# Graph network layer: four buffers for gathered sums and results, and an earlier second message product in the second phase

## The edit

Gathered sums get four buffers (the two of before and the two halves of dense work buffers that are free in the second phase) and so do results. GpSimd gathers up to four groups ahead of the last finished addition and scatters in iteration i the results of group i-7, where it was i-5. TensorE computes p_z for group i-2 ahead of the transposes of x1 of group i-1, where it was last in the iteration; ScalarE takes the silu of p_z ahead of the square of p_o and the copy of p_t. A wait on the dense stage's x1 stands before the first gather. The computation is the same.

```diff
--- before.py
+++ after.py
@@ -238,6 +238,8 @@
         efg = vd[0][:, 0:P]
         eft = vd[1][:, 0:P]
         sqo = sqv[:, 0:G * F]
+        pg = [xg[0][:, :, 0:F], xg[1][:, :, 0:F]] + [a[:, 0:G * F].rearrange("p (g f) -> p g f", g=G) for a in zd]
+        res = [a[:, :, :] for a in sm] + [a[:, P:P + G * F].rearrange("p (g f) -> p g f", g=G) for a in vd]
 
         p_t, p_x, p_w, p_z, p_s, p_d, p_e, p_o = (ps(n) for n in
                                                   ("p_t", "p_x", "p_w", "p_z", "p_s", "p_d", "p_e", "p_o"))
@@ -267,14 +269,14 @@
         a_run = sem("a_run"); a_sum_ps = sem("a_sum_ps"); a_sum = sem("a_sum")
         a_acc = [sem("a_acc0"), sem("a_acc1")]; a_lin = [sem("a_lin0"), sem("a_lin1")]; a_chain = sem("a_chain")
 
-        b_pl = [sem("b_pl0"), sem("b_pl1")]; b_pg = [sem("b_pg0"), sem("b_pg1")]
+        b_pl = [sem("b_pl0"), sem("b_pl1")]; b_pg = [sem(f"b_pg{k}") for k in range(4)]
         b_more = sem("b_more"); b_pl_ps = sem("b_pl_ps"); b_mores = sem("b_mores"); b_run = sem("b_run")
         b_sum_ps = sem("b_sum_ps"); b_v = sem("b_v"); b_sq = sem("b_sq"); b_var = sem("b_var"); b_var2 = sem("b_var2"); b_x1 = sem("b_x1")
         b_ef = sem("b_ef"); b_ef_ps = sem("b_ef_ps"); b_eft = sem("b_eft")
         b_xt_ps = sem("b_xt_ps"); b_xt = sem("b_xt"); b_h_ps = sem("b_h_ps"); b_h = sem("b_h")
         b_m_ps = sem("b_m_ps"); b_m = sem("b_m"); b_agg = sem("b_agg"); b_carry = sem("b_carry"); b_n_ps = sem("b_n_ps"); b_n = sem("b_n")
         b_o_ps = sem("b_o_ps"); b_sqo = sem("b_sqo"); b_out = sem("b_out")
-        b_sct = [sem("b_sct0"), sem("b_sct1")]; b_chain = sem("b_chain")
+        b_sct = [sem(f"b_sct{k}") for k in range(4)]; b_chain = sem("b_chain")
 
         def live(i):
 
@@ -492,20 +494,21 @@
             pool.wait_ge(a_acc[0], 16 * G * ((GROUPS + 1) // 2))
             pool.wait_ge(a_acc[1], 16 * G * (GROUPS // 2))
 
-            for i in range(GROUPS + 5):
-                q = i % 2
+            pool.wait_ge(x1d_set, CHUNKS)
+            for i in range(GROUPS + 7):
                 if i < GROUPS:
-                    wait(pool, b_v, i - 1)
+                    wait(pool, b_v, i - 3)
                     for j, t in enumerate(tiles(GROUPS - 1 - i)):
-                        gather(xg[q][:, j, 0:F], sums, dst_at[:, t:t + 1], b_pg[q])
-                if i == 2:
+                        gather(pg[i % 4][:, j, :], sums, dst_at[:, t:t + 1], b_pg[i % 4])
+                if i == 4:
                     pool.wait_ge(od_out, 16 * CHUNKS)
-                if i >= 5:
-                    wait(pool, b_out, i - 5 + 1)
-                    for j, t in enumerate(tiles(GROUPS - 1 - (i - 5))):
-                        scatter_some(out, out_at[:, t:t + 1], sm[1 - q][:, j, :], b_sct[1 - q])
-            pool.wait_ge(b_sct[0], 16 * G * ((GROUPS + 1) // 2))
-            pool.wait_ge(b_sct[1], 16 * G * (GROUPS // 2))
+                n = i - 7
+                if n >= 0:
+                    wait(pool, b_out, n + 1)
+                    for j, t in enumerate(tiles(GROUPS - 1 - n)):
+                        scatter_some(out, out_at[:, t:t + 1], res[n % 4][:, j, :], b_sct[n % 4])
+            for k in range(4):
+                pool.wait_ge(b_sct[k], 16 * G * len(range(k, GROUPS, 4)))
 
         @block.tensor
         def _(pe):
@@ -674,6 +677,10 @@
                     for j in range(G):
                         last_mm = tr(p_s[:, j * F:(j + 1) * F], run[q][:, j * P:(j + 1) * P], ident[0:F, 0:F])
                     last_mm.then_inc(b_sum_ps, 1)
+                if live(i - 2):
+                    wait(pe, b_h, i - 2 + 1)
+                    wait(pe, b_m, i - 2)
+                    mm(p_z[:, :], wt[:, 5, :], ht, start=True, stop=True).then_inc(b_m_ps, 1)
                 if live(i - 1):
                     wait(pe, b_x1, i)
                     wait(pe, b_xt, i - 1)
@@ -691,10 +698,6 @@
                         last_mm = mm(p_o[:, j * F:(j + 1) * F], xt[1 - q][:, j * P:(j + 1) * P], n2x[:, :], start=False,
                                      stop=j == G - 1)
                     last_mm.then_inc(b_o_ps, 1)
-                if live(i - 2):
-                    wait(pe, b_h, i - 2 + 1)
-                    wait(pe, b_m, i - 2)
-                    mm(p_z[:, :], wt[:, 5, :], ht, start=True, stop=True).then_inc(b_m_ps, 1)
 
             straight(GROUPS, body_a, 4)
             over_groups(pe, GROUPS, body_b, step=4, lag=B_LAG)
@@ -882,6 +885,10 @@
                 if live(i):
                     wait(act, b_ef_ps, i)
                     nc.scalar.copy(efg.rearrange("p (g f) -> p g f", g=G), edge[:, back(i), 0:EF]).then_inc(b_ef, 1)
+                if live(i - 2):
+                    wait(act, b_m_ps, i - 2 + 1)
+                    wait(act, b_agg, i - 2)
+                    A(mt, p_z[0:F, :], ACT.Silu, bias=be2_col[:, :]).then_inc(b_m, 1)
                 if live(i - 3):
                     wait(act, b_o_ps, i - 3 + 1)
                     wait(act, b_var2, i - 3)
@@ -890,10 +897,6 @@
                     wait(act, b_xt_ps, i)
                     wait(act, b_o_ps, i - 3 + 1)
                     nc.scalar.copy(xt[1 - q][:, :], p_t[:, :]).then_inc(b_xt, 1)
-                if live(i - 2):
-                    wait(act, b_m_ps, i - 2 + 1)
-                    wait(act, b_agg, i - 2)
-                    A(mt, p_z[0:F, :], ACT.Silu, bias=be2_col[:, :]).then_inc(b_m, 1)
 
             straight(GROUPS, body_a, 4)
             act.wait_ge(xd_in, 16 * CHUNKS)
@@ -1301,23 +1304,23 @@
                         0.0 if isinstance(i, int) and i == 0 else run[1 - q][:, 0:1], ALU.mult, ALU.add)\
                         .then_inc(b_run, 1)
                 if roots:
-                    for k in range(4, ROOT_STEPS):
-                        rsqrt_step(ch, k, NE)
+                    for n in range(4, ROOT_STEPS):
+                        rsqrt_step(ch, n, NE)
                     ch.need(ch.root)
                 if live(i - 1):
                     wait(dve, b_xt_ps, i - 1)
                     TT(halves(x1e), halves(wh[:, :, :]), bc(ry[:, 0:2 * G], F), ALU.mult).then_inc(b_x1, 1)
                 if live(i - 4):
-                    wait(dve, b_sct[q], (h - 2) * (16 * G))
-                    TT(sm[q][:, :, :], p_o[:, 0:G * F].rearrange("p (g f) -> p g f", f=F),
+                    wait(dve, b_sct[r], (k - 1) * (16 * G))
+                    TT(res[r], p_o[:, 0:G * F].rearrange("p (g f) -> p g f", f=F),
                        bc(ry[:, 2 * G:NE], F), ALU.mult).then_inc(b_out, 1)
                 if live(i):
                     wait(dve, b_x1, i)
                     wait(dve, b_sum_ps, i + 1)
                     TT(wh[:, :, F:2 * F], p_s[:, 0:G * F].rearrange("p (g f) -> p g f", f=F),
                        y_all[:, back(i), F:2 * F], ALU.add)
-                    wait(dve, b_pg[q], (h + 1) * (16 * G))
-                    TT(wh[:, :, 0:F], xg[q][:, :, 0:F], y_all[:, back(i), 0:F], ALU.add).then_inc(b_v, 1)
+                    wait(dve, b_pg[r], (k + 1) * (16 * G))
+                    TT(wh[:, :, 0:F], pg[r], y_all[:, back(i), 0:F], ALU.add).then_inc(b_v, 1)
 
             over_groups(dve, GROUPS, body_b, ch, B_STEPS, step=4, lag=B_LAG)
 
```

## The program it belongs to

```python
Wh = h @ W + b                                   # layer 0
sim = dot(Wh[row], Wh[col]) / max(norms, EPS)
prop = segment_sum((base * sim)[:, None] * Wh[col], row)   # positive and negative part
...
m_input = concatenate([x[row], x[col], edge_feat])         # layer 1
h = silu(m_input @ We1.T + be1)
m_ij = silu(h @ We2.T + be2)                     # the second message product
agg = segment_sum(m_ij, row, num_segments=N)
h2 = silu(concatenate([x, agg]) @ Wn1.T + bn1)
...                                              # h2 @ Wn2.T + bn2, residual, layer norm
```

## Where the time went without the edit

| what | value |
|---|---|
| profiled execution, its own time | 1644.58 us |
| its span in the profile | 1642.8 us |
| VectorE busy in the whole span | 1186.1 us (72%) |
| GpSimd busy in the whole span | 1184.2 us (72%) |
| TensorE busy in the whole span | 1123.3 us (68%) |
| ScalarE busy in the whole span | 739.6 us (45%) |
| window 1200 to 1300 us: TensorE, VectorE, ScalarE, GpSimd busy | 74.10, 68.16, 42.74, 75.43 us |
| granted TensorE clock in that window | 0.81 |
| first and last start of the square of wh (L877, 49 of them) | 1078.3 and 1596.3 us |

### Its profile

How to read it: one execution, slowest core, us unless ns; L and a number is a source line. 1 busy time by engine, 2 the same in 40 slices (tenths; PEclk the granted TensorE clock), 3 DMA queues, 4 the chain that set the end, 5 groups by cost and what they waited for, 6 DMA issues and landing times. The chain is left out here.

```text
span 1642.8 us, 32043 instructions
## 1 busy us (share of the span) xinstructions
PE 1123.3 (68%) x6462; PEld 852.4 (52%) x6462; DVE 1186.1 (72%) x4072; ACT 739.6 (45%) x1573; POOL 1184.2 (72%) x1190
## 2 busy tenths in 40 slices
PE   0115667878778878777778777557777777777773
PEld 0103455666666666666667666334445444544541
DVE  7777777788777777777777777756666666666663
ACT  2003544565555555545545555334444444444441
POOL 7777775677777777777777777256777777777764
PEclk9999999999989989999989998768887888788786
DMA  8984444333333333333333333211111111111110
GB/s 181 357 339 134 138 139 130 90 94 100 91 86 91 96 85 93 94 86 88 98 86 88 88 92 85 62 42 32 37 36 34 34 35 35 33 35 36 34 24 12
DMA packets 130388, 146.74 MB, mean 89 GB/s; under 512 B 77396, under 2 KB 80097, under 8 KB 130118
## 3 DMA queue, kind: packets, MB, share of 16 engines
q1 hardware_dynamic: 78128, 77.98, 15.8%
q0 software_dynamic: 37632, 41.31, 11.7%
q10 hardware_dynamic: 14486, 25.90, 4.1%
HBM read 65.11 MB, written 80.48 MB: 89 GB/s over the span
## 5 line engine op out<-in xcount | busy, mean ns | idle before, releaser
L457 POOL DMA_INDIRECT out_dram<-sm,out_at x196 | 211.0, 1077 | 95.1 <-issue 59.4
L453 POOL DMA_INDIRECT prop_sums<-sm,sum_at x196 | 198.2, 1011 | 91.3 <-issue 53.6
L449 POOL DMA_INDIRECT xg<-edge_rows,edge_at x196 | 189.3, 966 | 72.6 <-issue 71.1
L449 POOL DMA_INDIRECT xg<-prop_sums,dst_at x196 | 190.9, 974 | 70.3 <-issue 59.5
L449 POOL DMA_INDIRECT xg<-in_x_dram,src_at x196 | 195.8, 999 | 60.2 <-issue 58.8
L449 POOL DMA_INDIRECT y_all<-in_x_dram,dst_i x196 | 192.6, 983 | 59.6 <-issue 59.6
L571 PE MATMUL p_t<-x1t,wt 128*128 128x512 f32 x196 | 110.6, 646 | 96.3 <-ACT x1t L765 96.3
L537 PEld LDWEIGHTS p_e<-z_w,xdt 128*128 128x128 f32 x784 | 121.6, 221 | 5.5
L537 PE MATMUL p_e<-z_w,xdt 128*128 128x128 f32 x784 | 121.1, 305 | 0.0
L756 ACT ACTIVATE sqd<-p_e 128x512 f32<-128x512 f32 x98 | 58.5, 597 | 138.8 <-PE p_e L537 117.1
L1112 DVE SCALAR_TENSOR_TENSOR rw<-rw,rv 128x28 f32<-128x28 f32 (+1 forms) x459 | 83.6, 182 | 40.3 <-DVE rw L1110 1.2
(11 more groups left out here) (241 smaller groups left out, 3160.2 us busy)
## 6 DMA issues: line engine op xcount, KB each, us to landing
prop_sums<-y_all SPq DMA_DIRECT2D x49, 512.0 KB
xd<-in_x_dram SPq DMA_DIRECT2D x98, 256.0 KB
out_dram<-od ACTq DMA_DIRECT2D x98, 256.0 KB
edge_rows<-y_all SPq DMA_DIRECT2D x14, 686.0 KB, 3.9
prop_sorted<-sm SPq DMA_DIRECT2D x49, 128.0 KB
xd<-prop_sorted SPq DMA_DIRECT2D x25, 128.0 KB
y_all<-in_x_dram,dst_i POOLq DMA_INDIRECT x196, 3.4
xg<-in_x_dram,src_at POOLq DMA_INDIRECT x196
```

The source lines that it names most:

```text
L449: nc.gpsimd.indirect_dma_start(to, None, table, bass.IndirectOffsetOnAxis(ap=index, axis=0))\
L453: nc.gpsimd.indirect_dma_start(table, bass.IndirectOffsetOnAxis(ap=index, axis=0), of, None)\
L457: nc.gpsimd.indirect_dma_start(table, bass.IndirectOffsetOnAxis(ap=index, axis=0), of, None, bounds_check=N - 1, oob_is_err=False).then_in ...
```

## Measured

The kernel now needs 2.4% less time.

The changed kernel took 1607.31 us (median, 1606.12 to 1611.28) against 1648.15 us for the kernel before, the median of five executions: the ratio is 0.9764, 95% interval 0.9744 to 0.9785. It is faster by 2.4%, and 40.8 us between the medians.

The account below looks back on a forecast made before the run. The prediction took the serial chain through VectorE to bound the second phase at 10.8 us a group. About 0.5 us saved in each of 49 groups, 22 to 25 us, off 1644.87 us gave 1624 us, range 1610 to 1643.

Parts of the forecast that it names:

- The serial chain through VectorE sets the time, and no buffer of GpSimd's holds it up before the change: Second phase: VectorE's chain with short trips to ScalarE and TensorE bounds a group at 10.8 us; no stops for gathers or result buffers.
- p_z fits into the hole and p_t does not move, with p_z at 2.02 us: TensorE's wait for x1: p_z at 2.02 us just fits into the hole of 2.16 us, so p_t should not move.
- The stop of 0.9 us of the message scan goes: VectorE's message scan waits for the silu of p_z, 36.8 us in 41 stops, 0.9 each; early p_z removes that.
- Net 0.3 us in groups where ScalarE is the later, 0.8 in the others, 0.5 on average, 22 to 25 us: Saving per group: ScalarE's silu delays the square by up to 0.68 us, or fits its wait in 24 of 45 groups.
- The buffers are needed to keep the gain: GpSimd: buffers remove no VectorE wait, but its own 10.6 us a group against VectorE's 10.3 needs four groups' lead.
- the 14 us forecast: Second phase: VectorE gains about 0.3 us a group on GpSimd, some 14 us over the phase.
- the 40 us that four buffers allow: Second phase: four buffers allow GpSimd to run four groups, about 40 us, ahead.
- The way to a slower kernel, p_z at half clock pushing p_t and p_o: TensorE: p_z at 2.02 us ends late, second reduction 1.1 us later against 0.9 won; 1655 us, chance of slower 0.08.

## Review

### Why the prediction was right in direction and short in size

The main cause of the measured gain is a stop of VectorE that went. In the second phase of the kernel before, its scan over messages waited 0.82 us a group for the silu of p_z, since p_z ran last on TensorE, behind p_o, and mostly at half clock. In the changed kernel that stop is 0.4 us in all, and the second reduction, which waits for the square of p_o, stops 0.71 us a group instead of 0.49. The two together fell from 1.31 to 0.72 us, and a group takes 10.08 us instead of 10.79. The forecast had this mechanism; what it left out is TensorE's clock, which it held constant.

TensorE stood still for 2.16 us in each group ahead of p_t, the transposes of x1 (the hole), and the granted clock from 1110 to 1560 us was 0.81. p_z ran mostly at 1.2 GHz, half of the full 2.4: the median of its matmuls was 1061 ns. With p_z moved into the hole, the hole is 1.1 us, the granted clock is 0.90 and the median is 682 ns. By the Trainium skill, "TensorE: Matmul & The Clock Gate", Part 1, the throttled state is the default and activity releases it, and the two clocks are 1.2 and 2.4 GHz; the trace agrees as to the two speeds, 2.02 and 1.12 us for the same product.

The change does two things to that stop, and each gave nearly the whole gain when the other was left out or mostly so. In the table the clock is TensorE's granted clock from 1110 to 1560 us, the low groups are those of the last 44 with a mean clock below 0.85, and the stop is that of the message scan and of the second reduction together, per group:

| kernel | ratio to before | clock | low groups | a low group takes | another group takes | stop |
|---|---|---|---|---|---|---|
| before | 1 | 0.81 | 39 | 11.1 us | 9.7 us | 1.31 us |
| new buffers, old order | 0.9984 | 0.82 | 37 | 11.1 us | 9.7 us | 1.3 us |
| the same, p_z computed a second time in the hole | 0.9792 | 0.92 | 11 | 11.9 us | 9.7 us | 0.77 us |
| the same, second p_z one place earlier, ahead of p_s (the transposes of the sums) | 0.9944 | 0.83 | 34 | 11.2 us | 9.7 us | 1.3 us |
| changed kernel, but the silu at its old place | 0.9770 | 0.83 | 22 | 10.9 us | 9.6 us | 0.71 us |
| changed kernel | 0.9764 | 0.90 | 9 | 11.0 us | 10.0 us | 0.72 us |

- **The clock is enough.** With the old order and p_z merely computed a second time in the hole, the clock rose and the kernel took 1614.11 us, ratio 0.9792, against 1645.03 us and 0.9984 with the new buffers and no such product. Per group that is 10.72 to 10.13 us, 0.59 against the whole 0.71. With the same extra product placed ahead of the transposes of the sums, the hole stayed open at 1.6 us, the clock was 0.83 and the ratio 0.9944. So what counts is mostly where the product lies, not that TensorE has more work.
- **The early p_z is nearly enough at a clock that hardly rose.** With p_z in the hole and its silu at the old place the clock was 0.83, and the kernel still took 1612.26 us, ratio 0.9770: p_z ran ahead of the half-clock stretches (its longest matmul took 697 ns) and the scan's stop went. At a like clock the move shows in single groups: those with a mean clock of 0.73 to 0.77 take 10.9 us with p_z early and 11.9 us with the old order and the extra product. Even so, 22 groups ran at the low clock there and not 39, so the clock had a part in this run as well.

The two shares overlap and cannot be added. What the move would give if no group had changed its clock is an estimate: with 10.8 us for the 14 groups that had a clock of 0.71 to 0.78 (as the new order with one product more takes at 0.75), 10.0 us for the 5 groups at 0.92 or more, and anything between the two for the 25 at 0.80 to 0.84, the mean of the last 44 would be 10.3 to 10.7 us, where 10.9 was measured before and 10.2 after. So the move alone is worth 0.2 to 0.7 us a group, and how the gain divides stays open within that.

Point by point:

- **The serial chain through VectorE sets the time, and no buffer of GpSimd's holds it up before the change.** Right. With the buffers alone the ratio was 0.9984, interval 0.9965 to 1.0003.
- **p_z fits into the hole and p_t does not move, with p_z at 2.02 us.** It fits, but here is the step that failed: the 2.02 us, and with it TensorE's clock, was carried unchanged into the new place, where p_z took 1.12 us. The forecast put at nothing what a shorter hole does to the clock of all that follows. The sign was in the trace of before, where p_e, of the same shape, had a median of 594 ns against 1061 for p_z:

```profile
L670 PE MATMUL p_e<-xt,wt x98: 592/594/668, 1097.3 to 1619.4; 128*128 128x512 f32 x98
```

- **The stop of 0.9 us of the message scan goes.** It went, 0.4 us in all remain. Its length came from the half clock: with the old order and the hole filled it measured 0.23 us at the full clock and 0.88 at half.
- **Net 0.3 us in groups where ScalarE is the later, 0.8 in the others, 0.5 on average, 22 to 25 us.** Undersized; 0.71 us a group and 34.1 us between first and last square were measured. The sum is also off by itself: 21 groups at 0.3 and 24 at 0.8 give a mean of 0.57, or 28 us. Above all it took the mix of groups as fixed, and the low groups went from 39 to 9. Where the clock is full or nearly so, the new order costs time: such a group takes 10.0 us on average against 9.7 in the old order, since the silu stands ahead of the square of p_o and the second reduction starts 1.93 us after the first square instead of 1.37. At the low clock it saves about 1 us, more than the 0.8.
- **The buffers are needed to keep the gain.** Right. With the new order and two buffers each the kernel took 1628.38 us, ratio 0.9865, and VectorE stopped 13.5 us for gathered sums between 1110 and 1550 us. GpSimd's pace after is 10.71 us a group against 10.08: VectorE gains (10.71 - 10.08) x 44, about 28 us, on it, more than the 14 us forecast, and inside the 40 us that four buffers allow. GpSimd's last scatters still wait for VectorE (1.67 and 2.31 us), so it does not set the end.
- **The way to a slower kernel, p_z at half clock pushing p_t and p_o.** It did not come. TensorE still waited for x1 1.1 us each, in 36 groups of 45.

Left open: why the clock falls more often with p_z early and its silu at the old place (0.83, 22 low groups) than in the changed kernel (0.90, 9), although the hole before the transposes is the same 1.1 us. And a product more in the stop ahead of p_w gave 12 low groups, a clock of 0.91 and 1608.69 us, so filling that stop did not help. The filled hole is shown to raise the clock; what decides the remaining low groups is not.

### What to carry to other kernels

Where the same matmul shape has two durations in a trace, ask first what TensorE did before the slow one: an idle stretch in each iteration can be followed by products at half the speed. A product that the chain waits for can then be helped in two ways, by filling the idle stretch and by moving the product ahead of it, and the two gains overlap. Test them apart and cheaply: compute the product a second time in the hole with the order left as it is. And once the chain of one engine gets quicker than the average pace of the engine that feeds it, buffers that were worth nothing (0.998 alone) become worth a per cent (0.9865 without them, 0.9764 with them).

### What the runs showed of the hardware that was not expected

- More work made a kernel faster: one product of 1.1 us more per group, read by nobody, took 31 us off (1645.03 to 1614.11 us).
- The same extra product gave 2.1% in the hole before the transposes of x1 and 0.6% ahead of the transposes of the sums. TensorE was busy 82 us of 100 at a clock of 0.91 in the first case, and 84 of 100 at 0.82 in the second, so its busy time does not tell the clock.
- In the changed kernel the half-clock stretches start in the stop before p_t, 1.06 to 1.16 us long, and run through a whole iteration. Here is one, TensorE's timeline; the last row is back at the full clock:

```profile
1190.87 1.09 PE L688 MATMUL p_t<-ident,sqd 128*128 128x128 f32 x4 [1.09 <-DVE sqd L1312]
...
1192.18 1.81 PE L698 MATMUL p_o<-n2x,xt 128*128 128x64 f32 x8
...
1198.99 1.90 PE L673 MATMUL p_e<-xt,wt 128*128 128x512 f32 x2
...
1201.21 1.13 PE L683 MATMUL p_z<-x1d,wt 128*128 128x512 f32 x2
```

The group before, with a stop of 1.16 us at the same place, ran at the full clock. A stop of this length sometimes costs the clock and sometimes does not.
- The mean granted clock is no measure of the time: with 0.83 from 1110 to 1560 us one kernel took 1612.26 us (p_z early, its silu at the old place) and another 1638.17 us (p_z a second time ahead of the transposes of the sums). In the first no p_z met the low clock (the longest matmul took 697 ns), in the second most did (median 1061 ns).
